# Where a feed-forward piece stands among the matmuls of an expert tile

## What was changed

In the eight steps with a piece, the piece is issued inside the tile's step, between the first layer of tile s-1 and the second layer of tile s-4. Before, it came after the second layer (and, in step 5, after the router's matmuls). The orders of ScalarE, VectorE and GpSimd are unchanged.

```diff
-                moe.pe_tile(pe, s)
+                if s in (5, 7, 9, 11):
+                    moe.pe_tile(pe, s, lambda: ff.hidden(pe, f, (s - 5) // 2, beside=False))
+                elif s in (15, 17, 19, 21):
+                    moe.pe_tile(pe, s, lambda: ff.hidden(pe, f + 1, (s - 15) // 2, beside=False))
+                else:
+                    moe.pe_tile(pe, s)
...
-                if s in (5, 7, 9, 11):
-                    ff.hidden(pe, f, (s - 5) // 2, beside=False)
...
-                if s in (15, 17, 19, 21):
-                    ff.hidden(pe, f + 1, (s - 15) // 2, beside=False)
...
-    def pe_tile(self, pe, s):
+    def pe_tile(self, pe, s, beside=None):
...
             nc.tensor.matmul(o, self.x_lo[i % 2], self.e1_hi[:, cols], start=False, stop=True).then_inc(self.s_hps, 1)
+        if beside:
+            beside()
         i = s - 4
```

## The computation

```python
h3 = adaln(x, t, norm3_w, norm3_b)
u = h3 @ ff_w1 + ff_b1                         # 128 -> 1024
a, gate = split(u, 2)
x = a * gelu(gate) @ ff_w2 + ff_b2 + x         # 512 -> 128
# the experts
logits = tokens @ router_w.T
topk_vals, topk_idx = top_k(logits, 2)
weights = softmax(topk_vals)
h = gelu(einsum('td,edf->etf', tokens, w1))    # first layer, 128 -> 256
out_all = einsum('etf,efd->etd', h, w2)        # second layer, 256 -> 128
output = sum(weights * gathered(out_all, topk_idx))
```

## Where the time went without the edit

| | |
|---|---|
| measured time, median of 3 | 939.6 us |
| the profiled execution's own time | 941.1 us |
| its span | 939.4 us |
| TensorE busy | 900.4 us (96%) |
| ScalarE busy | 726.0 us (77%) |
| VectorE busy | 657.2 us (70%) |
| GpSimd busy | 419.6 us (45%) |
| mean granted TensorE clock | 0.989 |
| TensorE share of the chain that ended last | 69% |

### Its profile

How to read it: one execution, slowest core, us unless ns; L and a number is a source line. 1 busy time by engine, 2 the same in 40 slices (tenths; PEclk the granted TensorE clock), 3 DMA queues, 4 the chain that set the end, 5 groups by cost and what they waited for, 6 DMA issues and landing times.

```text
span 939.4 us, 19841 instructions
## 1 busy us (share of the span) xinstructions
PE 900.4 (96%) x7208; PEld 725.3 (77%) x7208; DVE 657.2 (70%) x1805; ACT 726.0 (77%) x1314; POOL 419.6 (45%) x544
## 2 busy tenths in 40 slices
PE   7899999999999999999999999999999999998993
PEld 6577777777777777778778878877788877897882
DVE  5866666676676665567788877778787786776455
ACT  4788878888888888778877878877877878665672
POOL 2523222223333333454454455455446444377773
PEclk9999999999999999999999999999999999999997
DMA  7999950000992010110000000000000001133357
GB/s 220 200 164 230 160 102 23 1 1 2 28 8 3 3 44 7 29 30 12 22 21 15 15 24 24 23 19 23 13 18 24 18 19 35 38 83 84 96 161 232
DMA packets 108249, 53.40 MB, mean 57 GB/s; under 512 B 39538, under 2 KB 101579, under 8 KB 108155
## 3 DMA queue, kind: packets, MB, share of 16 engines
q1 hardware_dynamic: 102592, 41.99, 29.8%
q0 software_dynamic: 4480, 9.19, 2.9%
q10 hardware_dynamic: 1082, 0.96, 0.3%
HBM read 22.73 MB, written 29.39 MB: 55 GB/s over the span
## 4 chain that ended last, share of the span: by engine, by line
PE 69%; DVE 17%; ACT 4%; POOL 3%; DMA 2%; issue 2%; SPq 0%; POOLq 0%; DVEq 0%
PE two_banks L1049 10%; PE attn_ops L1090 10%; PE attn_ring L1067 5%; PE attn_ring L1080 5%; PE attn_ring L1069 5%; PE attn_ring L1068 5%; PE attn_ring L1034 4%; PE attn_ring L1036 4%; PE attn_ring L1035 4%; PE attn_ring L338 3%; DVE z L79 3%; ACT attn_V L745 2%; POOL moe_back L1859 2%; PE attn_ring L1940 2%; PE attn_ring L327 2%
## 5 line engine op out<-in xcount | busy, mean ns | idle before, releaser
L745 ACT COPY attn_V<-attn_ring 64x512 f32<-64x512 f32 x512 | 297.4, 581 | 111.0 <-PE attn_ring L1069 103.7
L652 POOL TENSOR_TENSOR attn_P<-attn_P,attn_inv 128x1024 f32<-128x1024 f32 x63 | 120.2, 1908 | 197.9 <-DVE attn_inv L850 197.6
L732 ACT COPY attn_G<-attn_ring 128x512 f32<-128x512 f32 x256 | 142.2, 600 | 13.3 <-PE attn_ring L1036 1.9
L1034 PE MATMUL attn_ring<-s_hi,A_hi 128*128 128x256 f32 x512 | 147.5, 288 | 1.9 <-ACT attn_V L745 1.6
L1035 PE MATMUL attn_ring<-s_lo,A_hi 128*128 128x256 f32 x512 | 143.1, 279 | 0.0
L1036 PE MATMUL attn_ring<-s_hi,A_lo 128*128 128x256 f32 x512 | 142.8, 279 | 0.0
L1090 PEld LDWEIGHTS attn_ops<-attn_V,attn_PT 128*64 128x64 f32 x2048 | 110.5, 137 | 22.4 <-issue 12.6
L1090 PE MATMUL attn_ops<-attn_V,attn_PT 128*64 128x128 f32 x2048 | 125.9, 276 | 0.0
L1049 PE MATMUL two_banks<-attn_G,hT 128*64 128x512 f32 x512 | 124.0, 605 | 0.6 <-DVE attn_P L843 0.6
L838 DVE TENSOR_REDUCE attn_top<-two_banks 128x16 f32<-128x1024 f32 x64 | 78.1, 1220 | 65.6 <-PE two_banks L1049 65.6
L298 POOL DMA_INDIRECT moe_rows<-ff_row,ff_slot x64 | 63.2, 988 | 87.8 <-DVE ff_row L482 66.5
(11 more groups left out here) (234 smaller groups left out, 1893.9 us busy)
## 6 DMA issues: line engine op xcount, KB each, us to landing
moe_rows<-moe_blank SPq DMA_DIRECT2D x1, 17680.0 KB, 99.7
attn_G<-moe_rows SPq DMA_DIRECT2D x71, 65.0 KB, 2.0
attn_P<-moe_back SPq DMA_DIRECT2D x14, 256.0 KB
c_in<-in_ctx SPq DMA_DIRECT2D x16, 128.0 KB, 2.2
ff_x<-in_x SPq DMA_DIRECT2D x16, 128.0 KB, 2.1
out<-y SPq DMA_DIRECT2D x7, 256.0 KB, 5.4
moe_back<-attn_G POOLq DMA_INDIRECT x71, 2.3
e<-in_L_xcond_attn_wo SPq DMA_DIRECT2D x4, 256.0 KB, 5.6
```

The costliest lines, as they stand in the source:

```text
L652: nc.gpsimd.tensor_tensor(pr[:], pr[:], inv[p][:].unsqueeze(2).to_broadcast([P, H, S]), ALU.mult).then_inc(s_P, 1)
L732: nc.scalar.copy(out, ring[bank_of[t]][:]).then_inc(s_free, 1)
L745: ins = nc.scalar.copy(V[n % 2][rows, 2 * p + b, QC * c:QC * c + QC, :], ring[bank_of[t]][rows, :])
L1034: nc.tensor.matmul(out, A_hi[:, h, :], s_hi_buf[u][:], start=True, stop=False)
```

## A guess before measuring

The prediction took nearly gapless TensorE to set the pace, through the last group's statistics, of GpSimd's back-to-back DMAs to the end. Step delays summed to 1.7 us: 939.6 + 1.7 = 941.3 us, range 939.6 to 942.5.

## Timing with the edit

Change in run time: +0.16%.

The kernel after took 941.01 us, the median of 22 runs (939.29 to 942.58), against 939.48 us for 22 runs of the kernel before (937.83 to 941.08). The ratio is 1.0016, with a 95% interval of 1.0009 to 1.0022, so it is slower by 1.5 us, between 0.8 and 2.1. The forecast was 941.3 us.

A forecast was written before the change was run, and what follows sets the result against it.

The forecast's parts named there:

- the case "same": Whole kernel: time stays within 0.2% of the kernel before; chance 0.49.
- TensorE is nearly gapless here and sets the pace of the last group's statistics: In the changed steps TensorE has only two kinds of gap; the last group's statistics, awaited by GpSimd at 850.15, hang on it.
- The end follows one for one: TensorE's 1.7 us delay reaches the end, as GpSimd issues indirect DMAs back to back after waiting 0.79 us for statistics.
- Step 7 costs 0.45 us: At step 7 the second layer no longer fills part of the piece's wait for VectorE's product: 0.45 us.
- The gelu comes 0.34 us later and holds the next first layer: ScalarE idles through the piece, then does the copy-out, about 0.34 us, ahead of gate, cast and gelu, delaying TensorE's first layer.
- The sum by step: TensorE delays: step 5 nothing, 7 0.45, 9 0.12, 11 0.34, 15 0.25, 17 and 19 0.12 each, 21 0.34; 1.7 us.
- Clearly slower: Second group's routing holds step 21's piece, 0.45 us, and slack at steps 15 to 19 is missing, 0.5: 942.2 us; slower 0.42.
- Faster: Earlier pieces bring the statistics forward and close GpSimd's 0.79 us gap: 938.8 us; chance 0.09.

## Review

### Why the prediction was right in the time and half right in the cause

The main cause: with a feed-forward piece ahead of the second layer, TensorE takes 1.18 us longer from the tile transposes of step 5 to those of step 24 (36.27 us against 35.09 in the traces; this is "the stretch") for the same instructions, and the kernel took 941.01 us against 939.48. Of the 1.18 us, 1.05 come from the steps right behind a piece (12, 16, 18, 20 and 22): there the second layer waits for the copy-out of the single bank that all second layers share, and with a second bank all 1.05 went away. Another 0.40 us come from step 7, where the piece waits for VectorE and the second layer no longer fills that wait. The other steps gave back 0.27 us.

The measured time lies 0.3 us below the forecast of 941.3 us, and the case "same", to which the prediction gave 0.49, came: the ratio is 1.0016, under its bound of 0.2%, though the interval reaches to 1.0022. The way to the number was in part another than the one forecast.

- **TensorE is nearly gapless here and sets the pace of the last group's statistics.** Right. The transposes of step 5 to the statistics' arrival at GpSimd took 37.63 us before and 38.81 after, the same 1.18 us.
- **The end follows one for one.** Borne out within wide intervals. With the 16 matmuls of the last group's output done twice in the kernel before, the stretch grew by 1.79 us, GpSimd's idle time by 1.82 us, and the time by 1.1 to 2.7 us (942.21 us). Between before and after, 1.11 of the 1.18 us are still there on GpSimd at 895 us; what comes behind scatters by more than the effect from one execution to the next.
- **Step 7 costs 0.45 us, as the second layer leaves the wait for the product.** Right. The wait went from 0.65 to 1.11 us, and with this piece alone put back behind the second layer the stretch fell by 0.45 us and the kernel took 940.18 us (1.0003 of the kernel before beside it, where the whole change has 1.0016).
- **The gelu comes 0.34 us later and holds the next first layer.** This is the step that failed, in mechanism. The first layer of step 13 started 0.03 us behind the transpose ahead of it, as a first layer does that waits for nothing. The copy-out did push the cast back, by 0.26 us (0.83 us behind step 12's transposes against 0.57). But before the change the gelu had been waiting for TensorE and not for the cast: it started 0.31 us behind the last first-layer matmul (826.52 to 826.83). After, with its input ready, it started 0.14 us behind the cast, where 0.31 lay between them before. So the gelu ended 1.38 us behind step 12's transposes (825.28 to 826.66) against 1.27 before (825.95 to 827.22), 0.11 us later and not 0.34. And another tie came first: the second layer of the next step needs the bank that ScalarE is copying out. With a second bank for the second layer this wait was gone, the stretch fell by 0.80 us and the kernel took 940.11 us (1.0002 of the kernel before beside it). Only then did the gelu hold the first layer of step 13, by 0.24 us, where it had held it by 0.12 us before the change.
- **The sum by step.** Predicted 0.12, 0.34, 0.25, 0.12, 0.12 and 0.34 for steps 9 to 21, 1.29 us; measured, as the delay of the step behind each, nothing for step 9 (steps 8 to 12 gave back 0.09 us in all), then 0.26, 0.19, 0.20, 0.20 and 0.20, together 1.05 us. These terms were sized by the wrong wait, and that 1.29 came so near to 1.05 is luck. It shows where other matmuls follow: the transposes and router matmuls that were counted as slack follow the second layer of the even step, hence behind the wait, and don't fill it; only the transposes at the end of step 9, and the router's and rank matmuls of steps 5 and 7, stand ahead of the next step's wait and do. All terms, 1.7 us, against 1.18 in the trace and 1.5 (0.8 to 2.1) in the time: too much by 0.5 us in the trace, within the interval in the time.
- **Clearly slower, if the second group's routing holds up the piece of step 21 and the slack of steps 15 to 19 isn't there.** The first half didn't come: step 21 took 1.88 us against 1.97 before. Of the second half, part came: the steps behind 17 and 19 grew by 0.20 us each, where 0.12 was counted.
- **Faster if earlier pieces bring the statistics forward.** It didn't come: the gap of 0.79 us at GpSimd grew to 1.31.

Why a place among the same instructions matters is one picture. Two loops between TensorE and ScalarE close once in each step: first layer, gelu, next first layer; and second layer, copy-out, next second layer. Each has one bank. TensorE's own work in a step without other work takes 1.13 us, but each loop takes 1.25: before the change the first layer of step 12 started at 826.20, its gelu ended at 827.22 and the next first layer started at 827.45; after it the second layer of step 11 started at 824.84, its copy-out ended at 825.86 and the next second layer started at 826.09. So a loop that has neither a piece nor other matmuls inside it holds TensorE. A piece behind the second layer lies inside both loops of the same transition, and covers both. A piece between the layers lies in the gelu's loop of this transition and in the copy-out's loop of the one before, so the copy-out's loop of this transition, from step 11 to 12 say, is left bare. The same second bank on the kernel before bears this out: it gained nothing in the five steps behind a piece (6.60 us together against 6.59), and 1.05 us on the kernel after (6.59 against 7.64).

The page "PSUM — Partial Sum Buffer" of the Trainium skill, section "PSUM bank collisions raise a hardware error", has the rule to "Semaphore-guard PSUM by **bank × quadrant** (by bank is the simple version), not by address", a quadrant being 32 partitions. The second layer's results lie on all 128 partitions, so by that rule other columns of the same bank would not have done while the copy-out reads it. No run here tried them; what the runs show is the cost of the wait, 0.12 us ahead of the second layer, and that another bank removes it. The page "Perfetto Trace Analysis" of the Trainium skill, section "Optimization Strategy", says that one gap that repeats on the engine that should be full can mean too little SBUF or PSUM for the next tile. The trace agrees: the five steps behind a piece grew by 0.19 to 0.26 us each, and a second buffer took that back.

### What to carry to other kernels

When independent work is moved within a step, draw for each bank the loop from writer to reader to writer, and ask which of the loops the work lay inside before and which it lies inside after. Where a piece must wait for another engine, work that is ready is better issued ahead of it: in step 7 this alone was 0.45 us. A change of 0.1% was found in the trace here by measuring its stretch from an unchanged instruction at its start, since the part before it scattered by 2 us here, while the unchanged steps from 5 up to 23 took 31.98 and 31.99 us in two executions (the kernel before, and it with the last output doubled behind them).

### What the runs showed of the hardware beyond what was expected

- A ScalarE instruction with its inputs ready starts before the one ahead has ended by the trace: the gelu 0.14 us behind a cast of 0.27 us (826.25 against 826.11), the gate 0.26 us behind a copy-out of 0.37 us. In the kernel before, where the later instruction waited for TensorE, it was 0.31 us from cast to gelu (826.52 to 826.83) and 0.33 us from copy-out to cast (827.28 to 827.61). So a distance read while an engine waits for its input was here no measure of what it does when the input is ready.
- From the end of ScalarE's read of a bank to the start of the TensorE matmul that waited for it, it is 0.23 us, for the copy-out (825.86 to 826.09) as for the gelu before the change (827.22 to 827.45). A wait of 0.12 us in the second layer cost 0.19 to 0.26 us per step, since its four matmuls then also took 0.51 to 0.58 us and not 0.44 to 0.45 to the next instruction. Why they did wasn't tried.
